# Second mixture: weights split once during routing and kept on chip, 128-row blocks, weights addressed by a register

**Trace summary.** How to read it: one execution, slowest core, us unless ns; L and a number is a source line. 1 busy time by engine, 2 the same in 40 slices (tenths; PEclk the granted TensorE clock), 3 DMA queues, 4 the chain that set the end, 5 groups by cost and what they waited for, 6 DMA issues and landing times. The chain is left out here.

```text
span 2361.1 us, 32562 instructions
## 1 busy us (share of the span) xinstructions
PE 1981.6 (84%) x10811; PEld 1642.2 (70%) x10811; DVE 1349.2 (57%) x2472; ACT 930.1 (39%) x1851; POOL 554.4 (23%) x624
## 2 busy tenths in 40 slices
PE   3888989589999938899699999999993899647881
PEld 2665666468888815677699999999992777336771
DVE  5767557544434424322466766766764786466664
ACT  2535435333222222121356555555552333225550
POOL 4310100330000021640243343343330000024440
PEclk9898898789999978899899999999996999968885
DMA  3200000101000030000566676676663310138776
GB/s 121 72 0 0 0 0 1 58 18 36 18 18 0 1 116 33 1 1 0 206 249 241 231 247 244 231 247 244 229 224 145 127 71 0 71 125 261 265 245 237
DMA packets 74321, 273.71 MB, mean 116 GB/s; under 512 B 16640, under 2 KB 20096, under 8 KB 65184
## 3 DMA queue, kind: packets, MB, share of 16 engines
q1 hardware_dynamic: 45088, 186.96, 23.0%
q0 software_dynamic: 27072, 81.94, 9.8%
q10 hardware_dynamic: 2112, 4.19, 0.5%
HBM read 223.69 MB, written 49.36 MB: 116 GB/s over the span
## 5 line engine op out<-in xcount | busy, mean ns | idle before, releaser
L1369 PE MATMUL m0e_ps_u<-m0e_rowsT,m0e_up_part 128*128 128x256 f32 (+1 forms) x1128 | 318.9, 283 | 5.6 <-DVE m0e_rowsT_rest L1305 5.6
L1369 PE MATMUL m0e_ps_u<-m0e_rowsT,m0e_up_part_rest 128*128 128x256 f32 (+1 forms) x1128 | 319.1, 283 | 0.0
L1369 PE MATMUL m0e_ps_u<-m0e_rowsT_rest,m0e_up_part 128*128 128x256 f32 (+1 forms) x1128 | 317.8, 282 | 0.0
L1369 PEld LDWEIGHTS m0e_ps_u<-m0e_rowsT,m0e_up_part 128*128 128x128 f32 (+1 forms) x1128 | 204.9, 182 | 8.0 <-issue 6.0
L1369 PEld LDWEIGHTS m0e_ps_u<-m0e_rowsT_rest,m0e_up_part 128*128 128x128 f32 (+1 forms) x1128 | 205.0, 182 | 2.2
L1369 PEld LDWEIGHTS m0e_ps_u<-m0e_rowsT,m0e_up_part_rest 128*128 128x128 f32 (+1 forms) x1128 | 204.9, 182 | 0.0
L1299 DVE TENSOR_TENSOR m0e_up_part_rest<-x,m0e_up_part 128x704 fp32r<-128x704 f32 x188 | 167.1, 890 | 46.5 <-ACT m0e_up_part L1245 39.9
L1214 POOL DMA_INDIRECT m_result<-m0e_y,m0e_put x94 | 96.3, 1024 | 247.7 <-DVE m0e_y L1336 233.4
L1245 ACT CAST m0e_up_part<-x 128x704 fp32r<-128x704 f32 x188 | 145.9, 777 | 16.1 <-DMA m0e_down<-in_m_down 16.1
L689 DVE TENSOR_TENSOR h<-ps_p,h 128x512 f32<-128x512 f32 x128 | 88.5, 692 | 105.7 <-PE ps_p L800 103.7
L120 POOL TENSOR_TENSOR norm_rstd<-norm_var_eps,minus_half 128x4 f32<-128x4 f32 x21 | 21.3, 1016 | 519.0 <-DVE norm_var_eps L104 518.9
(11 more groups left out here) (358 smaller groups left out, 5110.7 us busy)
## 6 DMA issues: line engine op xcount, KB each, us to landing
x<-in_m_up SPq DMA_DIRECT2D x47, 1408.0 KB, 6.3
m0e_down<-in_m_down SPq DMA_DIRECT2D x47, 768.0 KB, 8.9
x<-m_result SPq DMA_DIRECT2D x16, 1024.0 KB, 7.9
x<-in_m_up SPq DMA_DIRECT2D x23, 512.0 KB, 4.2
m1e_down<-in_m_down SPq DMA_DIRECT2D x23, 512.0 KB, 5.8
ff_raw<-in_ff SPq DMA_DIRECT2D x8, 1024.0 KB, 4.8
m_rows<-a SPq DMA_DIRECT2D x8, 1024.0 KB, 4.3
x<-m_result SPq DMA_DIRECT2D x16, 512.0 KB, 7.3
```

The lines of the kernel that those rows point to most:

```text
L1369: mm = pe.matmul(ps_u[m][0:size, side, :], up_parts[q][w][:, a, first:first + size], rowsT[x][:, a, :], start=(a == 0 and p == 0), stop=(a ...
```

**Timings so far.**

| | before |
|---|---|
| time, median of 3 runs (lowest to highest) | 2365.72 us (2362.16 to 2371.43) |
| the profiled execution: span in the trace | 2361.1 us |
| TensorE busy in that span | 1981.6 us (84%) |
| VectorE busy | 1349.2 us (57%) |
| ScalarE busy | 930.1 us (39%) |
| GpSimd busy | 554.4 us (23%) |
| data moved by DMA | 273.71 MB, mean 116 GB/s |

**Reference program.**

```python
h = _L0_tok_ref(x, L0_tok_weight, L0_tok_extra)
h = h + _L0_attn_ref(_layernorm(h), ...)      # attention and a feed-forward
h = h + _L0_ffn_ref(_layernorm(h), ...)       # first mixture, 16 experts, 4 a token
h = h + _L1_attn_ref(_layernorm(h), ...)
h = h + _L1_ffn_ref(_layernorm(h), ...)       # second mixture:

logits = jnp.tanh(xt @ Wg1.T) @ Wg2.T
_, top_idx = jax.lax.top_k(logits, K)         # K = 2 of E = 8
top_logits = jnp.take_along_axis(logits, top_idx, axis=1)
top_scores = jax.nn.softmax(top_logits.astype(jnp.float32), axis=1)
scores = jnp.zeros_like(logits).at[rows, top_idx].set(top_scores)
up = jnp.einsum('td,ehd->teh', xt, Wup) + bup
down = jnp.einsum('teh,eoh->teo', jax.nn.silu(up), Wdown) + bdown
out = jnp.einsum('te,teo->to', scores, down)
```

**Patch.** The routing of the second mixture gets blocks of 128 slots, 39 of them (before 23 of 256). While it routes, its stage also loads all eight experts' weights in 16 pieces of 1024 columns through two raw buffers; ScalarE casts each piece and GpSimd subtracts, and both parts stay in on-chip memory. The experts stage is a new function without loops: for each block the engines read the expert's number into a register and address the resident weights and biases with it. Rows are now the stationary operand of both products, and 256 and 512 columns of weights stream; the hidden layer is therefore transposed before the down product. VectorE adds both biases, which are broadcast to all partitions once. The combination has a buffer for all 32 results of a partition and loads them without waiting. The buffer `x` is allocated only for the first five stages. The bias's layout in memory changes with it. Where `2 * r.blocks` stood for the number of 128-slot columns, `r.columns` stands now.

```diff
+MC1 = MID1 // P
+PIECE1 = KC * MID1
...
-        self.blocks = (TOKENS * top + experts * (BLOCK - 1)) // BLOCK
-        self.slots = self.blocks * BLOCK
+    def __init__(self, k, name, experts, top, block):
+        self.name, self.experts, self.top, self.block = name, experts, top, block
+        self.blocks = (TOKENS * top + experts * (block - 1)) // block
+        self.slots = self.blocks * block
+        self.columns = self.slots // P
...
-        self.y = k.x[:, :, :].rearrange("p (g t c) n -> p g t c n", t=GT, c=r.top)
+        self.y = flat.rearrange("p (g t c) n -> p g t c n", t=GT, c=r.top)
+        self.deep = self.y.shape[1]
...
+    raw = [k.sb(f"m1_raw{i}", [P, PIECE1]) for i in range(2)]
+    raw_in = [k.sem(f"m1_raw_in{i}") for i in range(2)]
+    cut, cut_rest = k.sem("m1_cut"), k.sem("m1_cut_rest")
+    pieces = 2 * E1
+
+    def piece(s):
+        parts, src = (k.m1_up, d["m1_up"]) if s % 2 == 0 else (k.m1_down, d["m1_down"])
+        return [part[:, s // 2, :, :].rearrange("p c n -> p (c n)") for part in parts] + [src[s // 2, :, :]]
 
     with k.nc.Block() as block:
         @block.sync
         def _(sp):
-            sp.sem_inc(rows_out, FIRST)
+            def weights(some):
+                for s in some:
+                    if s >= 2:
+                        sp.wait_ge(cut_rest, s - 1)
+                    sp.dma_start(raw[s % 2][:, :], piece(s)[2]).then_inc(raw_in[s % 2], 16)
+
             sp.dma_start(wg1[:, :, :], row_chunks(d["wg1"])).then_inc(weights_in, 16)
             sp.dma_start(wg2[:, :], d["wg2"]).then_inc(weights_in, 16)
-            with sp.Fori(0, GROUPS) as g:
+            weights(range(2))
+            first = 2
+            for g, until in enumerate((2, 4, 6, pieces)):
                 sp.wait_ge(a_ready, g + 1)
-                sp.dma_start(r.rows[bass.ds(g * GN, GN), :].rearrange("(j p) n -> p j n", p=P), a[:, :, :])\
+                sp.dma_start(r.rows[g * GN:(g + 1) * GN, :].rearrange("(j p) n -> p j n", p=P), a[:, :, :])\
                     .then_inc(rows_out, 16)
-            sp.wait_ge(rows_out, FIRST + 16 * GROUPS)
+                weights(range(first, until))
+                first = until
+            sp.wait_ge(rows_out, 16 * GROUPS)
 
         @block.gpsimd
         def _(pool):
-            with pool.Fori(0, GROUPS - 1) as i:
-                norm_gpsimd(pool, k, norm, i)
+            def rest_of_weights(some):
+                for s in some:
+                    pool.wait_ge(cut, s + 1)
+                    pool.tensor_tensor(piece(s)[1], raw[s % 2][:, :], piece(s)[0], ALU.subtract)\
+                        .then_inc(cut_rest, 1)
+
+            norm_gpsimd(pool, k, norm, 0)
             routing_constants(pool, r, w)
+            rest_of_weights((0, 1))
+            norm_gpsimd(pool, k, norm, 1)
+            rest_of_weights((2, 3))
+            norm_gpsimd(pool, k, norm, 2)
+            rest_of_weights(range(4, pieces))
...
         def _(act):
             act.sem_inc(aT_ready, FIRST)
             act.sem_inc(r_out, FIRST)
-            with act.Fori(0, GROUPS) as g:
+            def cut_weights(some):
+                for s in some:
+                    act.wait_ge(raw_in[s % 2], 16 * (s // 2 + 1))
+                    act.copy(piece(s)[0], raw[s % 2][:, :]).then_inc(cut, 1)
+
+            first = 0
+            for g, until in enumerate((2, 4, 6, 8)):
                 for c in range(KC):
                     act.wait_ge(t_ready, FIRST + g * KC + (c + 1))
                     act.copy(aT[:, c, :], ps_a[c][:, :]).then_inc(aT_ready, 1)
+                cut_weights(range(first, until))
+                first = until
                 act.wait_ge(rt_mm, g + 1)
                 act.activation(tanhT[:, :], ps_r[0:E1, :], ACT.Tanh).then_inc(rt_out, 1)
                 act.wait_ge(r_mm, g + 1)
-                act.copy(w.scores[:, bass.ds(g * GT, GT), :],
+                act.copy(w.scores[:, g * GT:(g + 1) * GT, :],
                          ps_q[:, 0:GT * E1].rearrange("p (t e) -> p t e", t=GT)).then_inc(r_out, 1)
             act.wait_ge(gap_ready, 1)
             act.activation(gap[:, :, :], gap[:, :, :], ACT.Exp).then_inc(exp_ready, 1)
+            cut_weights(range(first, pieces))
...
 
 def mixture_second_experts(k, d):
-    experts(k, d, k.route1, MID1, False)
+
+    r, n, nb = k.route1, "m1e", k.route1.blocks
+    AHEAD_ROWS = 2
+    up, down = k.m1_up, k.m1_down
+    up_bias = k.a[:, :, :].rearrange("p j n -> p (j n)").rearrange("p (e n) -> p e n", e=E1)
+    down_bias = k.sb(f"{n}_down_bias", [P, E1, D])
+    rows = [k.sb(f"{n}_rows{i}", [P, D]) for i in range(AHEAD_ROWS)]
+    two = lambda name, shape: [k.sb(f"{n}_{name}{part}", shape, F32R) for part in ("", "_rest")]
+    rowsT = [two(f"rowsT{i}", [P, KC, P]) for i in range(2)]
+    hid = [k.sb(f"{n}_hid{i}", [P, MID1]) for i in range(2)]
+    hidT = two("hidT", [P, MC1, P])
+    y = [k.sb(f"{n}_y{i}", [P, D]) for i in range(2)]
+    ps_t = k.ps(f"{n}_ps_t", [P, KC, P])
+    ps_h = k.ps(f"{n}_ps_h", [P, MC1, P])
+    ps_u = [k.ps(f"{n}_ps_u{i}", [P, MID1]) for i in range(2)]
+    ps_d = [k.ps(f"{n}_ps_d{i}", [P, D]) for i in range(2)]
...
+
+    def expert_of(engine, b):
+        return engine.value_load(r.expert[0:1, b:b + 1], min_val=0, max_val=E1 - 1)
+
+    with k.nc.Block() as block:
+        @block.sync
+        def _(sp):
+            sp.dma_start(up_bias.rearrange("p e n -> p (e n)"), d["m1_up_bias"].to_broadcast([P, E1 * MID1]))\
+                .then_inc(up_bias_in, 16)
+            sp.dma_start(down_bias[:, :, :].rearrange("p e n -> p (e n)"),
+                         d["m1_down_bias"].to_broadcast([P, E1 * D])).then_inc(down_bias_in, 16)
+
+        @block.gpsimd
+        def _(pool):
+            def gather(b):
+                if b >= AHEAD_ROWS:
+                    pool.wait_ge(turned, b - AHEAD_ROWS + 1)
+                pool.indirect_dma_start(rows[b % AHEAD_ROWS][:, :], None, r.rows, bass.IndirectOffsetOnAxis(
+                    ap=r.token[:, b:b + 1].bitcast(U32), axis=0)).then_inc(rows_in[b % AHEAD_ROWS], 16)
+
+            def send_back(b):
+                pool.wait_ge(y_ready, b + 1)
+                pool.indirect_dma_start(r.result, bass.IndirectOffsetOnAxis(
+                    ap=r.back[:, b:b + 1].bitcast(U32), axis=0), y[b % 2][:, :], None).then_inc(y_out[b % 2], 16)
+
+            for b in range(3):
+                gather(b)
+            for b in range(nb):
+                if b + 3 < nb:
+                    gather(b + 3)
+                send_back(b)
+            for i in range(2):
+                pool.wait_ge(y_out[i], 16 * ((nb + 1 - i) // 2))
+
+        @block.scalar
+        def _(act):
+            def cut_rows(b):
+                act.wait_ge(turned, b + 1)
+                if b >= 2:
+                    act.wait_ge(up_mm, b - 1)
+                act.copy(rowsT[b % 2][0][:, :, :], ps_t[:, :, :]).then_inc(rows_cut, 1)
+
+            def silu(b):
+                act.wait_ge(biased, b + 1)
+                act.activation(hid[b % 2][:, :], hid[b % 2][:, :], ACT.Silu).then_inc(acted, 1)
+
+            def cut_hidden(b):
+                act.wait_ge(hid_turned, b + 1)
+                if b >= 1:
+                    act.wait_ge(down_mm, b)
+                act.copy(hidT[0][:, :, :], ps_h[:, :, :]).then_inc(hid_cut, 1)
+
+            cut_rows(0)
+            cut_rows(1)
+            silu(0)
+            cut_rows(2)
+            for b in range(nb):
+                cut_hidden(b)
+                if b + 1 < nb:
+                    silu(b + 1)
+                if b + 3 < nb:
+                    cut_rows(b + 3)
+
+        @block.vector
+        def _(v):
+            def rest_of_rows(b):
+                v.wait_ge(rows_cut, b + 1)
+                v.tensor_tensor(rowsT[b % 2][1][:, :, :], ps_t[:, :, :], rowsT[b % 2][0][:, :, :], ALU.subtract)\
+                    .then_inc(rows_rest, 1)
+
+            def add_up_bias(b, e):
+                v.wait_ge(up_mm, b + 1)
+                if b >= 2:
+                    v.wait_ge(hid_turned, b - 1)
+                v.tensor_tensor(hid[b % 2][:, :], ps_u[b % 2][:, :],
+                                up_bias[:, bass.ds(e, 1), :].rearrange("p a n -> p (a n)"), ALU.add)\
+                    .then_inc(biased, 1)
+
+            def rest_of_hidden(b):
+                v.wait_ge(hid_cut, b + 1)
+                v.tensor_tensor(hidT[1][:, :, :], ps_h[:, :, :], hidT[0][:, :, :], ALU.subtract)\
+                    .then_inc(hid_rest, 1)
+
+            def add_down_bias(b, e):
+                v.wait_ge(down_mm, b + 1)
+                if b >= 2:
+                    v.wait_ge(y_out[b % 2], 16 * (b // 2))
+                v.tensor_tensor(y[b % 2][:, :], ps_d[b % 2][:, :],
+                                down_bias[:, bass.ds(e, 1), :].rearrange("p a n -> p (a n)"), ALU.add)\
+                    .then_inc(y_ready, 1)
+
+            rest_of_rows(0)
+            rest_of_rows(1)
+            v.wait_ge(up_bias_in, 16)
```

(179 more changed lines are left out.)

**Outcome.** The kernel now needs 0.77% more time.

| | before | after |
|---|---|---|
| time, median (lowest to highest), 4 runs each | 2363.94 us (2361.79 to 2371.43) | 2385.25 us (2381.22 to 2387.03) |
| the profiled execution: span in the trace | 2361.1 us | 2385.2 us |
| data moved by DMA | 273.71 MB | 251.58 MB |

The ratio is 1.0077, with a 95% interval of 1.006 to 1.0094: slower by 0.8%. The two spans, 24.1 us apart, divide as follows. Each mark is read from the timeline: the end of the last addition to `h` in the second attention, the last slot that VectorE computes, the first up matmul, the end of the last bias add, the end of the span.

A forecast was written before the change was run, and what follows sets the result against it. The prediction took the second mixture's expert loop as the bound, after the change by a round of send-back and gather; -7 (loop) +8 (routing) -5 (first matmul) -5 (combination) = -9 us gave 2356 us, range 2315 to 2400.

The forecast's parts named there:

- the splits cost some 8 us in routing: Routing: splitting sixteen weight pieces, about 2.3 us each on GpSimd, ends the stage some 8 us later.
- scores held back by the splits: Routing: the splits should hold back the scores of the last groups, ending the stage some 8 us later.
- The loop won 7 us: Expert loop of the second mixture: 39 blocks at 5.0 us take 195 us, 7 us less than before.
- the 65 us that the matmuls promise: Expert loop: the gain the matmuls alone would give, 65 us, which the prediction did not expect to get.
- 0.5 us for a register read on TensorE's queue: Expert loop: assumed part of the about 10 us round over two blocks; no row has a price for it.
- The first matmul comes 5 us sooner: After routing: the first up matmul comes about 5 us sooner, for no weights are loaded.
- The combination gains 5 us: Combination after the expert loop: its loads all start at once, which gains about 5 us.
- The strongest way to the other side: Expert loop: register read and addresses stall TensorE's queue over 1 us more a block; about 2395 us; slower by over 0.5% 0.31.
- some 3.5 us that the prediction worked out for its matmuls and transposes: Expert loop: a new block's 12 up and 6 down matmuls and six transposes take about 3.5 us.

**Why the prediction was wrong.**

**The main cause.** The kernel became 21 us slower because GpSimd's weight subtractions, put beside routing, made VectorE wait: with these subtractions left out, a second ScalarE cast of each piece in their place and everything else of the change kept, the kernel took 2364.2 us, level with the kernel before (2366.3 us beside it), against 2385.25 us with the change. And the shorter expert loop did not pay for it, because each gather of rows stood behind a send-back: with the gathers issued one block sooner, and the subtractions still there, the changed kernel took 2336.7 us.

**The step that failed: the splits cost some 8 us in routing.** The prediction added up -7 us for the loop, +8 for routing, -5 for the first matmul and -5 for the combination, -9 in all; the spans grew by 24 us, and 22 of the 33 us between the two are this term. Routing went from 72.2 to 101.8 us, 29.6 us more. The prediction priced a split on GpSimd by its own duration, 2.3 us, which was right (2.34), and reckoned only with scores held back by the splits. It took GpSimd's instructions to cost VectorE's own nothing. In the trace VectorE's scaling of a group went from 1.9 to 5.95 us in two of three groups, 8 us, and the chain from the first maximum to the last slot from 28.4 to 41.3 us, 13 us more, with instructions of 8 and 32 columns lasting 2.3 us until GpSimd's subtraction ended. With the subtractions left out the scaling took 1.9 us in every group, the chain 27.8 us and routing 82.1. The Trainium skill, on its page "SBUF — State Buffer", section "SBUF: two separate sides", states a rule for this: VectorE and GpSimd share one pair of ports as an exclusive lock, taken for a whole instruction by whichever starts first, and "the other fully blocks"; on VectorE's side it holds for instructions with two SBUF inputs, against a GpSimd instruction that reads SBUF, or in one of its fast modes that take both pairs ("2-port"). The trace agrees, with 2.32 us for an instruction of two SBUF inputs that takes 0.17 with GpSimd idle, and 4.01 us for a GpSimd instruction that ran into a VectorE one. Additions with one input in PSUM were not held: 15 small ones took 2.97 us beside a subtraction, as before the change.

The rest of the 29.6 us: 3.7 us are the first group's row store, which waited behind two weight loads in the queue; with the store put in front, VectorE waited 7.2 us for it instead of 10.9, and routing was 3.7 us shorter. Another 3.7 us lie between the last scaling and the first maximum (12.6 us against 8.9), where VectorE waits for the last group's scores. This is a delay of the scores, as the prediction named one, but not by the splits: ScalarE had cast its two pieces 1.7 us before TensorE's matmuls let it go on. TensorE itself was slower there. Its transposes and scoring matmuls of this group, first before and then after:

```profile
2054.38 1.96 PE L2177 MATMUL m_ps_a<-ident,a 128*128 128x128 f32 x16 [1.35 <-DVE a L107]
2057.26 3.59 PE L2182 MATMUL m_ps_r<-m_aT,wg 128*8 128x512 f32 x8 [0.92 <-ACT m_aT L2160]
...
2068.11 3.67 PE L2227 MATMUL m_ps_a<-ident,a 128*128 128x128 f32 x16 [5.13 <-DVE a L107]
2072.55 5.85 PE L2232 MATMUL m_ps_r<-m_aT,wg 128*8 128x512 f32 x8 [0.77 <-ACT m_aT L2207]
```

The clock granted over this stretch was 1.00 before, the level of 2.4 GHz. After, it was 0.50 in the transposes (2068 to 2072.5 us), the level of 1.2 GHz, and 0.61 on average in the matmuls behind them. TensorE had stood idle for 1.4 us ahead of the transposes before, and for 5.1 us after. This share was read from the traces and not tested.

**The loop won 7 us: held.** The prediction said that the loop would not gain the 65 us that the matmuls promise, because a gather stands behind a send-back, at 5.0 us a block. Measured were 5.09 us a block on average, 4.93 in a round without further delay, and 4 us gained in all; two more kernels with the same loop took 2.4 and 4.5 us less in it than this one. One term of the prediction's round, 0.5 us for a register read on TensorE's queue, had no row behind it. In the round read from the trace TensorE stood idle for 0.22 us at that place, and with the gathers sooner not at all. The mechanism was shown: with the gather in front of the send-back, a block took 3.87 us and the loop 154.3 us instead of 202.1.

**The first matmul comes 5 us sooner: did not happen.** It came 14.2 us after the last slot, against 14.0. The weight loads are gone, but the biases, broadcast to all partitions, are 3 MB, and the first gather landed after 8.9 us, the median being 3.4. With the biases loaded after the first gathers the first matmul did come 5.4 us sooner, but a later gather was slow instead, and the loop took 6 us more, of which 3.2 lie at its start.

**The combination gains 5 us: nothing measured.** The stretch from the last bias add to the end is 2.4 us shorter, but these lie ahead of the combination's first instruction. Its first addition waits 3.6 us for its load, as before the change. Loading all groups at once has little to give, since VectorE sets the pace; each group's eight additions last 6.33 us and start every 6.9 us, as they did before:

```profile
2359.78 6.33 DVE L1442 SCALAR_TENSOR_TENSOR h<-m_y,m_weight_group,h 128x512 f32<-128x512 f32 x8 [0.26 <-DVE m_weight_group L1436]
...
2366.68 6.34 DVE L1442 SCALAR_TENSOR_TENSOR h<-m_y,m_weight_group,h 128x512 f32<-128x512 f32 x8 [0.26 <-DVE m_weight_group L1436]
```

**The strongest way to the other side** was a stall of over 1 us a block by register reads and addresses. It did not come: matmuls follow one another every 0.12 and 0.23 us as before, and a whole block takes 3.87 us when rows are there, against some 3.5 us that the prediction worked out for its matmuls and transposes. The kernel did end slower, but in routing, a way that the prediction did not name.

**What to carry to other kernels.**

Before work goes to an idle GpSimd, look at what VectorE does in that stretch: here a chain of tiny instructions, those with two SBUF inputs above all, paid 1.7 to 2.2 us for each GpSimd instruction of 2.34 us that one of them ran into. When a block gets shorter, look first for the round that does not shrink with it; here it was the send-back and the landing of a gather, and moving the gather one place ahead in the program gave 48 us without a new buffer. A load moved away from a loop still has to pass somewhere: here a store of 1 MB behind two such loads was done 3.7 us later.

**What the runs showed of the hardware.**

- A GpSimd subtraction over 1024 columns takes 2.34 us. While it runs, VectorE instructions over 8 and 32 columns of SBUF lasted 2.32 and 2.33 us, and 0.17 and 0.18 us with GpSimd idle. A reciprocal over 16 columns and a reduction of 128 columns, with one input each, took 0.25 and 0.28 us beside it, as without it.
- A gather of 128 rows of 2 KB landed in 3.4 us (median) where few other transfers ran (DMA share 0.30), in 4.5 us (median) beside the weight loads of the kernel before (0.77), and in 8.9 us beside 3 MB of broadcast biases.
- In the middle of the loop (2140 to 2280 us) TensorE's granted clock was 0.96 with the waits for rows, where TensorE was busy 110 of 140 us, and 1.00, the level of 2.4 GHz, without them, where it was busy 134.
